# First matmul of an expert layer turned round: W1 as the stationary operand, from a copy made per tile, and a denser slot plan

## The chip, the cores and the metric

One NeuronCore of one Trainium2 chip runs the whole program. The metric is device time in microseconds (us). Engines: PE is TensorE (PEld its weight loads), DVE is VectorE, ACT is ScalarE, POOL is GpSimd, SP is SyncE, which here only issues DMAs. POOL issues the indirect DMAs (gather and scatter by row numbers).

## The reference

```python
# x: 16 x 256 tokens of 128 features; 8 experts, F = 512, top 2
x = x + 0.5 * moe(layernorm(x))            # first expert layer
x = x + linear_attention(layernorm(x))     # 16 heads of 8
x = x + 0.5 * moe(layernorm(x))            # same expert weights again

def moe(x):
    logits = x @ router_w + router_b
    scores, idx = top_k(logits, 2); gates = softmax(scores)
    # for each expert e: out += gate_e * (relu(x @ W1[e] + b1[e]) @ W2[e] + b2[e])
```

All matrices are float32.

## The kernel before, in words

The 4096 tokens are 32 blocks of 128, and 16 "units" (one batch row, two blocks each). Tokens are sorted by expert: POOL scatters each normalised row twice (one per chosen expert) into a region per expert in DRAM (`slot_rows`). SP then loads "tiles" of 128 rows that belong to one expert. There are four **phases** of SH = 39 tiles (156 in all): phases 0 and 1 are the first expert layer for the first and second half of the tokens, phases 2 and 3 the second layer. Below T(n) is the start of the first PE instruction of tile n; tiles 39, 78 and 117 open phases 1, 2 and 3.

For one tile: SP loads it (`load`, L311; 12 buffers); PE transposes it (`transpose_tile`, L717); ACT copies the result to SBUF (`xT`, L532); PE multiplies (`up`, L724: xT is stationary, 512 columns of W1 of the tile's expert move); ACT applies Relu (`hidden`, L536); PE transposes the result in four pieces (`transpose_hidden`, L730); ACT copies it (`copy_hT`, L540); PE multiplies by W2 (`down`, L739: four pieces of W2, each stationary, 128 columns of hT move); DVE adds b2 (`y`, L1077). In phases 0 to 2 SP stores the result (`store`, L315; it is issued eight tiles behind the load); in phase 3 POOL scatters it back to token order (`scatter_y`, L459).

Every float32 matmul is two passes in the trace (the counts of L724 and L739 are twice those in the code); a transpose is one.

All engines walk the same list of **slots**. A tile starts in its slot and its steps come in the following ones. In phases 1 and 2 the units run too: unit u starts in `UNIT_SLOT[u]`, two slots after the one before it, and takes 17 slots: combining the gathered expert outputs into X (DVE, after POOL's four gathers of that unit, L451), layernorm, attention, layernorm, router logits, choice of experts, and placement (`PLACE`, the 16th slot after its first), after which POOL scatters the unit's rows for the next phase (L402, one block in each slot, two DMAs).

SP's order is what matters at a change of phase. It goes through n = 0, 1, 2, ...; for each n it issues load(n) and then store(n - 8). Ahead of the first load of a phase it fills the ends of the regions (`fill_ends`, L302 and L303, nine DMAs) and waits for those and for all scatters of that phase. Ahead of each fourth tile it reads the four tiles' rows from a table into registers. POOL's gathers of a phase wait for all stores of the phase before.

Of the kernel before, what the change touches and what calls it, by code (L numbers as in the profile page):

```python
# [5 lines left out]
def build_macaron_block(nc, x, Wq, bq, Wd, bd, Wu, bu, Wo, bo, router_w, router_b, W1, b1, W2, b2, out):  # L6
# [12 lines left out]
    P = 128  # L19
# [5 lines left out]
    E, F = b1.shape  # L25
# [8 lines left out]
    HU = UNITS // 2  # L34
# [9 lines left out]
    GT = 4  # L44
    GROUPS = T // GT
    HG = GROUPS // 2
    GB, YB, YL = 12, 8, 4
    STORE_LAG = 8
    BIG = 3.0e38

# [11 lines left out]

    AFTER = 7
    TILE_SLOT, UNIT_SLOT = list(range(SH)), []
    for half in range(2):
        start = TILE_SLOT[-1] + 1
        UNIT_SLOT += [start + AFTER + 2 * u for u in range(HU)]
        free = [s for s in range(start, start + 2 * SH) if not (s >= start + AFTER and s < start + AFTER + 2 * HU and (s - start - AFTER) % 2 == 1)]  # L70
        TILE_SLOT += free[:SH]
    TILE_SLOT += range(TILE_SLOT[-1] + 1, TILE_SLOT[-1] + 1 + SH)
    TILE_IN = {s: n for n, s in enumerate(TILE_SLOT)}
# [20 lines left out]
    with ctx:  # L94
        def sb(name, shape, dt=fp32):
            return ctx.enter_context(nc.sbuf_tensor(name, shape, dt))

        def sem(name):
            return ctx.enter_context(nc.semaphore(name))
# [61 lines left out]

        xg = sb("xg", [P, GB, DW])
        xT = sb("xT", [P, 2, P])
        hb = sb("hb", [P, 2, F])
        xT0 = hb
        hT = sb("hT", [P, 2, F])
        yt = sb("yt", [P, YB, D])
        y_units = sb("y_units", [P, 2 * YL, PT, K, D])

# [29 lines left out]
        s_st = [sem(f"tile_stored{i}") for i in range(YB)]  # L199
        s_sc = [sem(f"tile_scattered{i}") for i in range(YB)]  # L200
        s_gT, s_xT, s_up = sem("tile_transposed"), sem("xT_ready"), sem("up_done")
        s_hb, s_hp, s_hT = sem("hidden"), sem("hidden_transposed"), sem("hT_ready")
        s_dn, s_y = sem("down_done"), sem("y_ready")
        s_yg = [sem(f"y_gathered{i}") for i in range(YL)]
        s_c0, s_c1 = sem("first_choice_added"), sem("second_choice_added")
# [53 lines left out]
        def _(sp):  # L259
# [46 lines left out]
            def load(n, row):  # L306
                wait(sp, s_gT, n - GB + 1)
                if n - GB >= 3 * SH:
                    m = n - GB
                    sp.wait_ge(s_sc[m % YB], 16 * scatters_of(m % YB, m + 1))  # L310
                sp.dma_start(xg[:, n % GB, :], xs[n // SH][bass.ds(row, P), :]).then_inc(s_ld[n % GB], 16)  # L311

            def store(n):
                sp.wait_ge(s_y, n + 1)
                sp.dma_start(ys[n // SH][n % SH * P:(n % SH + 1) * P, :], yt[:, n % YB, :]).then_inc(s_st[n % YB], 16)  # L315
# [12 lines left out]
            for n in range(TILES + STORE_LAG):  # L328
                if n < TILES:
                    phase, k = n // SH, n % SH  # L330
                    if k == 0:
                        fill_ends(phase)
                        sp.wait_ge(s_row, phase + 1)
                        sp.wait_ge(s_fill[phase], 16 * (E + 1))
                        sp.wait_ge(s_disp[phase], 16 * TH * K)
                    if k % 4 == 0:
                        in_rows = list(rows_of(sp, row0, phase, k, min(k + 4, SH)))
                    load(n, in_rows[k % 4])
                m = n - STORE_LAG
                if 0 <= m < 3 * SH:  # L340
                    store(m)
# [12 lines left out]
        def _(po):  # L354
# [108 lines left out]
            for s in range(TILE_SLOT[SH], SLOTS_ALL):  # L463
                for j in range(PT):
                    for u in unit_at(s, j - 3):
                        gather(0, u, j)
                for u in unit_at(s, RSTD_A):
                    rstd("a", u)
                for u in unit_at(s, RSTD_R):
                    rstd("r", u)  # L470
                for u in unit_at(s, PLACE):
                    if u % 2:
                        waiting += [(FIRST + u // 2, u // 2 * GT + i) for i in range(GT)]
                for g, t in waiting[:1]:
                    scatter(g, t, 0)
                    scatter(g, t, 1)
                waiting = waiting[1:]
                for n in tile_at(s, 5):
                    if n >= 3 * SH:
                        scatter_y(n)  # L480
                        m = n - 3 * SH - 1
                        if m >= 0 and m % 2 == 0 and m // 2 < TH:
                            gather(1, m // 2 // PT, m // 2 % PT)

        @block.scalar
        def _(act):
# [46 lines left out]

            def hidden(n):
                act.wait_ge(s_up, n + 1)
                A_.activation(hb[:, n % 2, :], bank[1][:, :], ACT.Relu).then_inc(s_hb, 1)  # L536

            def copy_hT(n):
                act.wait_ge(s_hp, n + 1)
                A_.activation(hT[:, n % 2, :], bank[2][:, :], ACT.Copy).then_inc(s_hT, 1)  # L540

            def normalise_a(u):
                N = norm["a"]
# [53 lines left out]


            for s in range(SLOTS_ALL):
                for n in tile_at(s, 3):  # L600
                    copy_hT(n)
                for u in unit_at(s, COPY_R):
                    copy_xT("r", u)
                for u in unit_at(s, COPY_A):
                    copy_xT("a", u)
                for u in unit_at(s, PARTS):
                    kv_parts(u)
                    q_parts(u)
                for u in unit_at(s, NORM_R):
                    normalise_r(u)  # L610
                for n in tile_at(s, 0):
                    copy_x(n)
                for n in tile_at(s, 1):
                    hidden(n)
                for u in unit_at(s, TO):
                    copy_oT(u)
                for u in unit_at(s, NORM_A):
                    normalise_a(u)
                for u in unit_at(s, LOGITS):
                    if u >= HU:  # L620
                        normalise_again(u)
                for half in (2, 3):
                    if s == UNIT_SLOT[(half - 1) * HU - 1] + PLACE + 1:
                        gates(half)

        @block.tensor
        def _(pe):
# [71 lines left out]
            pe.wait_ge(s_row, 2)  # L699
            for c in range(2, 4):  # L700
                pe.wait_ge(s_wraw[c], 16)
            pe.wait_ge(s_wc, 2)
            pe.wait_ge(s_fr, 2)

            expert = [None] * TILES
# [11 lines left out]
                M.transpose(bank[0][:, 0:P], xg[:, n % GB, 0:D], ident[:, :]).then_inc(s_gT, 1)  # L717

            def up(n):
                w = W1s[:, :, :].rearrange("p e f -> p (e f)")  # L720
                e, o = expert[n], bank[1][:, :]
                pe.wait_ge(s_xT, n + 1)
                wait(pe, s_hb, n)
                M.matmul(o, xT[:, n % 2, :], w[:, bass.ds(e * F, F)], start=True, stop=True).then_inc(s_up, 1)  # L724

            def transpose_hidden(n):
                pe.wait_ge(s_hb, n + 1)
                wait(pe, s_hT, n)
                for c in range(FC):
                    last = M.transpose(bank[2][:, c * P:(c + 1) * P], hb[:, n % 2, c * P:(c + 1) * P], ident[:, :])  # L730
                last.then_inc(s_hp, 1)

            def down(n):
                w = W2s[:, :, :].rearrange("p g d -> p (g d)")
# [104 lines left out]
            for s in range(SLOTS_ALL):  # L839
                for u in unit_at(s, CTX):  # L840
                    context(u)
                for u in unit_at(s, TO):
                    transpose_out(u)
                for u in unit_at(s, OZ):
                    out_z(u)
                for u in unit_at(s, LOGITS):
                    logits(u)
                for u in unit_at(s, PROJ):
                    project(u)
                for n in tile_at(s, 0):  # L850
                    transpose_tile(n)
                for n in tile_at(s, 1):
                    up(n)
                for n in tile_at(s, 0):
                    know_experts(n)
                for u in unit_at(s, QKV):
                    k_v(u)
                    query(u)
                for u in unit_at(s, TR_R):
                    transpose_r(u)  # L860
                for u in unit_at(s, TR_A):
                    transpose_a(u)
                for u in unit_at(s, RANK):
                    if u % 2:
                        second_ranks(u)
                for n in tile_at(s, 2):
                    transpose_hidden(n)
                for n in tile_at(s, 3):
                    down(n)
                for u in unit_at(s, PLACE):  # L870
                    if u % HU == HU - 1:
                        second_totals(u // HU)

        @block.vector
        def _(dv):
# [270 lines left out]
                dv.wait_ge(s_lgc, u + 1)  # L1146

            for s in range(SLOTS_ALL):
                for n in tile_at(s, 4):
                    y(n)  # L1150
                for u in unit_at(s, PLACE):
                    if u % 2:
# [4 lines left out]
                for u in unit_at(s, PLACE + 1):  # L1157
                    if u % HU == HU - 1:
# [1 line left out]
                        if u < HU:  # L1160
                            results(2)
                        gates(2 + u // HU)
                for n in tile_at(s, 3):
                    know_experts(n)
                for u in unit_at(s, CTX):
                    if u == 0:
# [12 lines left out]
                for u in unit_at(s, COMBINE):  # L1179
                    combine_gathered(0, u)  # L1180
                    statistics("a", u)
                for n in tile_at(s, 5):
                    m = n - 3 * SH - 4
                    if m >= 0 and m % 4 == 0 and m // 4 < HU:
                        combine_gathered(1, m // 4)
# [27 lines left out]
```

## Time and profile before

| | us |
|---|---|
| median of three runs (lowest, highest) | 580.71 (579.21, 582.46) |
| the profiled execution, its own time | 580.27 |
| span of its trace, first to last instruction | 578.5 |
| mean granted TensorE clock | 0.977 |
| PE busy, PEld busy | 476.5, 366.4 |
| DVE, ACT, POOL busy | 229.7, 299.5, 301.5 |
| DMA moved | 53.42 MB, 92 GB/s |

In the trace times are microseconds from the start of the span. A row of the timeline is: start, duration, engine, line, operation, output<-inputs, and in brackets how long the engine sat idle before it and what ended that. Several instructions of one line are merged in a row (x8), whose duration is theirs together. The end of a matmul in the trace is modelled, so starts are compared with starts.

### The profile page before, as it was taken

How to read it: one execution, taken by the hardware profiler on the slowest of the kernel's cores; microseconds unless marked ns; L12 is line 12 of the kernel's file. 1: busy time of each engine (PE TensorE's matmuls, PEld its weight loads, DVE VectorE, ACT ScalarE, POOL GpSimd, SP SyncE). 2: the span in 40 equal slices, each digit the busy share in tenths (PEclk: the TensorE clock that was granted, in tenths of full speed). 3: DMA queues.
4: the chain of work that ended last, by engine and by line, in shares of the span. 5: the costliest groups of instructions: out<-in, count | busy, mean ns of one | idle time of the engine just before them, and what ended most of it. 6: DMA issues, size and time to landing. Idle time of an engine off the chain costs nothing.

```text
span 578.5 us, 11052 instructions
## 1 busy us (share of the span) xinstructions
PE 476.5 (82%) x2947; PEld 366.4 (63%) x2947; DVE 229.7 (40%) x976; ACT 299.5 (52%) x721; POOL 301.5 (52%) x363
## 2 busy tenths in 40 slices
PE   3407399999999799989798978998989899988950
PEld 3406167777766678777576757776767676766740
DVE  6690701111114588544511358766451112121216
ACT  4205146556545577655444556876765465554520
POOL 5687677300017883357610678525672067777740
PEclk9999999999999899899989999999999999999995
DMA  8973324222334221013233332111334232222417
GB/s 213 283 243 95 90 79 117 79 58 61 90 94 104 62 65 33 30 56 91 84 105 83 97 80 64 38 29 50 88 97 122 73 79 75 74 75 77 116 36 206
DMA packets 73285, 53.42 MB, mean 92 GB/s; under 512 B 10594, under 2 KB 65928, under 8 KB 73228
## 3 DMA queue, kind: packets, MB, share of 16 engines
q1 hardware_dynamic: 64814, 35.67, 23.3%
q0 software_dynamic: 8416, 17.06, 10.0%
q8 instruction: 29, 0.48, 0.4%
q14 instruction: 26, 0.21, 0.1%
HBM read 28.12 MB, written 25.03 MB: 92 GB/s over the span
## 4 chain that ended last, share of the span: by engine, by line
PE 47%; POOL 19%; issue 10%; DVE 9%; DMA 8%; ACT 3%; SPq 3%; DVEq 1%; POOLq 0%; ACTq 0%
PE bank L739 14%; PE bank L724 13%; POOL y_units L451 12%; PE bank L730 6%; PE bank L647 3%; DMA y_units<-expert_rows,result_i 2%; POOL expert_rows_by_token L459 2%; DMA slot_rows<-fill 2%; DVE X L1097 2%; PE bank L717 2%; SPq L302 2%; POOL slot_rows L402 2%; PE bank L636 1%; POOL rs_a L437 1%; PE bank L761 1%
## 5 line engine op out<-in xcount | busy, mean ns | idle before, releaser
L739 PE MATMUL bank<-W2s,hT 128*128 x1248 | 168.5, 278 | 15.2 <-DVE yt L1077 12.3
L739 PEld LDWEIGHTS bank<-W2s,hT 128*128 128x128 f32 x1248 | 153.1, 193 | 19.4 <-issue 19.1
L724 PE MATMUL bank<-W1s,xT 128*128 x312 | 164.7, 610 | 0.7 <-ACT xT L532 0.7
L451 POOL DMA_INDIRECT y_units<-expert_rows,result_i x96 | 93.3, 972 | 120.3 <-DMA expert_rows<-yt 64.6
L402 POOL DMA_INDIRECT slot_rows<-XN,slot_i x128 | 126.3, 987 | 54.6 <-issue 36.2
L1077 DVE TENSOR_TENSOR yt<-bank,b_all 128x128 f32<-128x128 f32 x156 | 45.4, 291 | 259.6 <-PE bank L739 237.3
L536 ACT ACTIVATE hb<-bank 128x512 f32<-128x512 f32 x156 | 93.2, 598 | 89.2 <-PE bank L724 89.0
L730 PEld LDWEIGHTS bank<-ident,hb 128*128 128x128 f32 x624 | 76.8, 142 | 74.2 <-issue 72.1
L540 ACT ACTIVATE hT<-bank 128x512 f32<-128x512 f32 x156 | 92.4, 592 | 8.2 <-PE bank L730 7.6
L532 ACT ACTIVATE xT<-bank 128x128 f32<-128x128 f32 x156 | 43.3, 278 | 101.7 <-PE bank L717 100.9
L730 PE MATMUL bank<-ident,hb 128*128 128x128 f32 x624 | 94.7, 275 | 1.4 <-issue 1.2
L459 POOL DMA_INDIRECT expert_rows_by_token<-yt,xg x39 | 39.2, 1004 | 42.1 <-DVE yt L1077 33.9
L717 PE MATMUL bank<-ident,xg 128*128 128x128 f32 x156 | 44.0, 282 | 9.4 <-DMA xg<-slot_rows 5.9
L1097 DVE SCALAR_TENSOR_TENSOR X<-y_units,gate,X 128x128 f32<-128x128 f32 x128 | 39.4, 349 | 28.8 <-DMA y_units<-expert_rows,result_i 20.2
L724 PEld LDWEIGHTS bank<-W1s,xT 128*128 128x128 f32 x312 | 48.4, 196 | 2.1 <-issue 1.9
L636 PE MATMUL bank<-ident,XN 128*128 128x128 f32 x32 | 8.8, 429 | 26.1 <-ACT XN L493 26.1
L717 PEld LDWEIGHTS bank<-ident,xg 128*128 128x128 f32 x156 | 23.1, 148 | 10.9 <-DMA xg<-slot_rows 6.5
L437 POOL TENSOR_TENSOR rs_r<-ve_r,minus_half 128x2 f32<-128x2 f32 x16 | 11.6, 725 | 30.7 <-DVE ve_r L1090 30.5
L493 ACT ACTIVATE XN<-X,shift,rs 128x127 f32<-128x127 f32 x30 | 12.3, 481 | 27.0 <-POOL shift L392 27.0
L636 PEld LDWEIGHTS bank<-ident,XN 128*128 128x128 f32 x32 | 6.4, 233 | 26.5 <-ACT XN L493 18.6
L547 ACT ACTIVATE xn_a<-X,shift_a,rs_a 128x127 f32<-128x127 f32 x32 | 14.0, 487 | 12.9 <-POOL shift_a L439 12.8
L647 PEld LDWEIGHTS bank<-rw,hb 128*128 128x128 f32 x64 | 14.2, 328 | 6.5 <-ACT hb L499 6.5
(150 smaller groups left out, 464.7 us busy)
## 6 DMA issues: line engine op xcount, KB each, us to landing
xg<-slot_rows SPq DMA_DIRECT2D x156, 66.0 KB, 1.9
expert_rows<-yt SPq DMA_DIRECT2D x117, 64.0 KB, 1.6
slot_rows<-fill SPq DMA_DIRECT2D x32, 66.0 KB, 1.7
X<-in_L_attn_x_dram SPq DMA_DIRECT2D x8, 256.0 KB, 4.2
y_units<-in_L_ffn_W_dram SPq DMA_DIRECT2D x2, 1024.0 KB
slot_rows<-XN,slot_i POOLq DMA_INDIRECT x128
out_dram<-X SPq DMA_DIRECT2D x16, 128.0 KB, 2.7
y_units<-expert_rows_by_token SPq DMA_DIRECT2D x8, 256.0 KB, 5.6
```

The costliest lines, as they stand in the source:

```text
L402: G.indirect_dma_start(out=xs[phase], out_offset=bass.IndirectOffsetOnAxis(ap=slot_i[:, layer, t, k:k + 1], axis=0), in_=rows, in_offset=N ...
L451: G.indirect_dma_start(out=y_units[:, v % YL, j, k, :], out_offset=None, in_=ys[phase], in_offset=bass.IndirectOffsetOnAxis(ap=result_i[:, ...
L459: G.indirect_dma_start(out=y_tok, out_offset=bass.IndirectOffsetOnAxis(ap=xg[:, n % GB, D:D + 1].bitcast(i32), axis=0), in_=yt[:, n % YB, ...
L532: A_.activation(xT[:, n % 2, :], bank[0][:, 0:P], ACT.Copy).then_inc(s_xT, 1)
L536: A_.activation(hb[:, n % 2, :], bank[1][:, :], ACT.Relu).then_inc(s_hb, 1)
L540: A_.activation(hT[:, n % 2, :], bank[2][:, :], ACT.Copy).then_inc(s_hT, 1)
L717: M.transpose(bank[0][:, 0:P], xg[:, n % GB, 0:D], ident[:, :]).then_inc(s_gT, 1)
L724: M.matmul(o, xT[:, n % 2, :], w[:, bass.ds(e * F, F)], start=True, stop=True).then_inc(s_up, 1)
L730: last = M.transpose(bank[2][:, c * P:(c + 1) * P], hb[:, n % 2, c * P:(c + 1) * P], ident[:, :])
L739: last = M.matmul(o, hT[:, n % 2, c * P:(c + 1) * P], w[:, bass.ds(e * F + c * D, D)], start=(c == 0), stop=(c == FC - 1))
L1077: V.tensor_tensor(yt[:, n % YB, :], bank[4][:, 0:D], b2_all[:, bass.ds(expert[n] * D, D)], ALU.add).then_inc(s_y, 1)
L1097: V.scalar_tensor_tensor(xt, rows[:, j, k, :], gate[:, layer, k, u * PT + j:u * PT + j + 1], xt, ALU.mult, ALU.add).then_inc((s_c0, s_c1)[ ...
```

## The change

`up` uses W1 as the stationary operand: four pieces of 128 columns of W1, each loaded as weights, with the tile's 128 columns of xT moving. The result comes out already transposed (512 hidden features as four pieces of 128 partitions, in one PSUM bank), so `transpose_hidden` and its copy go, and Relu writes hT. The stationary operand is read from `w1t`, a copy of the tile's expert's W1 (128 partitions of 512 float32), which SP makes with a DMA from SBUF to SBUF, one per tile, into five buffers. That copy waits for the `up` of five tiles before. SP therefore also reads the tiles' experts from a table. `down`, `y` and `scatter_y` move one slot ahead. Of the 16 slots in which units start, four instead of eight are left without a tile, and the first unit starts nine instead of seven slots into the phase: a phase with units is 43 instead of 47 slots.

```diff
-    AFTER = 7
+    AFTER = 9
     for half in range(2):
         start = TILE_SLOT[-1] + 1
         UNIT_SLOT += [start + AFTER + 2 * u for u in range(HU)]
-        free = [s for s in range(start, start + 2 * SH) if not (s >= start + AFTER and s < start + AFTER + 2 * HU and (s - start - AFTER) % 2 == 1)]
+        free = [s for s in range(start, start + 2 * SH) if not (s >= start + AFTER and s < start + AFTER + 2 * HU and (s - start - AFTER) % 4 == 3)]
...
+            def copy_w1(n, e):
+                wait(sp, s_up, n - WB + 1)
+                sp.dma_start(w1t[:, n % WB, :], W1s[:, :, :].rearrange("p e f -> p (e f)")[:, bass.ds(e * F, F)]).then_inc(s_w1t[n % WB], 16)
...
                     if k == 0:
                         fill_ends(phase)
                         sp.wait_ge(s_row, phase + 1)
+                        sp.wait_ge(s_eid, phase + 1)
+                        if phase == 0:
+                            sp.wait_ge(s_wc, 2)
...
                     if k % 4 == 0:
                         in_rows = list(rows_of(sp, row0, phase, k, min(k + 4, SH)))
+                        experts = list(experts_of(sp, n))
                     load(n, in_rows[k % 4])
+                    copy_w1(n, experts[k % 4])
...
             def hidden(n):
                 act.wait_ge(s_up, n + 1)
-                A_.activation(hb[:, n % 2, :], bank[1][:, :], ACT.Relu).then_inc(s_hb, 1)
-
-            def copy_hT(n):
-                act.wait_ge(s_hp, n + 1)
-                A_.activation(hT[:, n % 2, :], bank[2][:, :], ACT.Copy).then_inc(s_hT, 1)
+                wait(act, s_dn, n - 1)
+                A_.activation(hT[:, n % 2, :], bank[1 + n % 2][:, :], ACT.Relu).then_inc(s_hT, 1)
...
             def up(n):
-                w = W1s[:, :, :].rearrange("p e f -> p (e f)")
-                e, o = expert[n], bank[1][:, :]
+                pe.wait_ge(s_w1t[n % WB], 16 * (n // WB + 1))
                 pe.wait_ge(s_xT, n + 1)
-                wait(pe, s_hb, n)
-                M.matmul(o, xT[:, n % 2, :], w[:, bass.ds(e * F, F)], start=True, stop=True).then_inc(s_up, 1)
-
-            def transpose_hidden(n):
-                pe.wait_ge(s_hb, n + 1)
-                wait(pe, s_hT, n)
+                wait(pe, s_hT, n - 1)
                 for c in range(FC):
-                    last = M.transpose(bank[2][:, c * P:(c + 1) * P], hb[:, n % 2, c * P:(c + 1) * P], ident[:, :])
-                last.then_inc(s_hp, 1)
+                    last = M.matmul(bank[1 + n % 2][:, c * P:(c + 1) * P], w1t[:, n % WB, c * P:(c + 1) * P], xT[:, n % 2, :], start=True, stop=True)
+                last.then_inc(s_up, 1)
...
                 for n in tile_at(s, 2):
-                    transpose_hidden(n)
-                for n in tile_at(s, 3):
                     down(n)
```

In DVE's list `y` moves from `tile_at(s, 4)` to `tile_at(s, 3)`, and in POOL's `scatter_y` from `tile_at(s, 5)` to `tile_at(s, 4)`.

## Rows read from the trace of the kernel before

**Rows 1.** Timeline of PE, one tile's period in phase 0.

```profile
112.06 1.06 PE L739 MATMUL bank<-W2s,hT 128*128 x8
112.95 0.27 PE L717 MATMUL bank<-ident,xg 128*128 128x128 f32 x1
113.06 1.02 PE L724 MATMUL bank<-W1s,xT 128*128 x2
113.92 0.60 PE L730 MATMUL bank<-ident,hb 128*128 128x128 f32 x4
114.36 1.06 PE L739 MATMUL bank<-W2s,hT 128*128 x8
```

**Rows 2.** Groups by line: count, busy us, mean ns, idle before, its releaser.

```profile
L739 PEld LDWEIGHTS bank<-W2s,hT 128*128 128x128 f32 x1248 | 153.1, 193 | 19.4 <-issue 19.1
...
L540 ACT ACTIVATE hT<-bank 128x512 f32<-128x512 f32 x156 | 92.4, 592 | 8.2 <-PE bank L730 7.6
```

**Rows 3.** Stretches: each engine's busy us, then granted clock, DMA share, GB/s.

```profile
12.00:16.00 4.00, 3.31 (x17) 2.59 (x15) 3.03 (x17) 2.12 (x5) 0.28 (x2) 1.00 1.07 222
...
77.00:150.00 73.00, 73.00 (x480) 56.63 (x479) 9.02 (x31) 43.36 (x95) 22.97 (x28) 1.00 0.29 79
```

**Rows 4.** Timeline of SP's queue around the change from phase 0 to 1.

```profile
148.08 0.33 SPq L315 DMA_DIRECT2D expert_rows<-yt  x1
...
158.64 0.35 SPq L311 DMA_DIRECT2D xg<-slot_rows  x1
159.04 0.42 SPq L315 DMA_DIRECT2D expert_rows<-yt  x1
159.66 0.34 SPq L311 DMA_DIRECT2D xg<-slot_rows  x1
...
162.05 0.43 SPq L315 DMA_DIRECT2D expert_rows<-yt  x1
163.57 0.34 SPq L311 DMA_DIRECT2D xg<-slot_rows  x1
...
168.62 0.43 SPq L315 DMA_DIRECT2D expert_rows<-yt  x1
```

**Rows 5.** PE: transposes of tiles 34, 39, 53, 68, 78 and 117.

```profile
147.45 0.27 PE L717 MATMUL bank<-ident,xg 128*128 128x128 f32 x1
...
160.47 0.33 PE L717 MATMUL bank<-ident,xg 128*128 128x128 f32 x1 [1.35 <-DMA xg<-slot_rows]
...
222.51 0.27 PE L717 MATMUL bank<-ident,xg 128*128 128x128 f32 x1
...
279.90 0.27 PE L717 MATMUL bank<-ident,xg 128*128 128x128 f32 x1
...
309.68 0.33 PE L717 MATMUL bank<-ident,xg 128*128 128x128 f32 x1 [2.10 <-DMA xg<-slot_rows]
...
454.15 0.33 PE L717 MATMUL bank<-ident,xg 128*128 128x128 f32 x1 [2.48 <-DMA xg<-slot_rows]
```

**Rows 6.** Timeline of POOL: gathers and scatters that open or close a stretch.

```profile
171.38 0.98 POOL L451 DMA_INDIRECT y_units<-expert_rows,result_i  x1 [64.56 <-DMA expert_rows<-yt]
...
217.30 0.95 POOL L451 DMA_INDIRECT y_units<-expert_rows,result_i  x1 [0.30 <-issue]
...
281.36 0.95 POOL L402 DMA_INDIRECT slot_rows<-XN,slot_i  x1 [1.31 <-DVE slot_i L932]
...
290.26 0.95 POOL L402 DMA_INDIRECT slot_rows<-XN,slot_i  x1 [0.30 <-issue]
...
468.30 0.99 POOL L451 DMA_INDIRECT y_units<-expert_rows,result_i  x1 [0.30 <-issue]
...
559.79 0.98 POOL L459 DMA_INDIRECT expert_rows_by_token<-yt,xg  x1 [0.86 <-DVE yt L1077]
```

**Rows 7.** Timeline of PE: a pass group behind a wait in phase 1.

```profile
288.69 1.89 PE L739 MATMUL bank<-W2s,hT 128*128 x8 [2.55 <-DVE yt L1077]
```

**Rows 8.** DMA issues: count, median us from issue to landing.

```profile
y_units<-expert_rows,result_i POOLq DMA_INDIRECT x96, 2.6
```

More of the change, by code:

```diff
@@ L46, in build_macaron_block @@
     HG = GROUPS // 2
-    GB, YB, YL = 12, 8, 4
+    GB, WB, YB, YL = 12, 5, 8, 4
     STORE_LAG = 8
@@ L163, in build_macaron_block @@
         xT = sb("xT", [P, 2, P])
-        hb = sb("hb", [P, 2, F])
-        xT0 = hb
+        w1t = sb("w1t", [P, WB, F])
         hT = sb("hT", [P, 2, F])
+        xT0 = hT
         yt = sb("yt", [P, YB, D])
@@ L201, in build_macaron_block @@
         s_gT, s_xT, s_up = sem("tile_transposed"), sem("xT_ready"), sem("up_done")
-        s_hb, s_hp, s_hT = sem("hidden"), sem("hidden_transposed"), sem("hT_ready")
+        s_hT = sem("hT_ready")
+        s_w1t = [sem(f"tile_W1_copied{i}") for i in range(WB)]
         s_dn, s_y = sem("down_done"), sem("y_ready")
@@ L477, in _ @@
                 waiting = waiting[1:]
-                for n in tile_at(s, 5):
+                for n in tile_at(s, 4):
                     if n >= 3 * SH:
@@ L599, in _ @@
             for s in range(SLOTS_ALL):
-                for n in tile_at(s, 3):
-                    copy_hT(n)
                 for u in unit_at(s, COPY_R):
@@ L701, in _ @@
                 pe.wait_ge(s_wraw[c], 16)
-            pe.wait_ge(s_wc, 2)
             pe.wait_ge(s_fr, 2)
@@ L866, in _ @@
                 for n in tile_at(s, 2):
-                    transpose_hidden(n)
-                for n in tile_at(s, 3):
                     down(n)
@@ L1148, in _ @@
             for s in range(SLOTS_ALL):
-                for n in tile_at(s, 4):
+                for n in tile_at(s, 3):
                     y(n)
@@ L1162, in _ @@
                         gates(2 + u // HU)
-                for n in tile_at(s, 3):
+                for n in tile_at(s, 2):
                     know_experts(n)
@@ L1181, in _ @@
                     statistics("a", u)
-                for n in tile_at(s, 5):
+                for n in tile_at(s, 4):
                     m = n - 3 * SH - 4
```

## The prediction

> **What bounds the kernel now.** I read first the page's slices, which show PE nearly full from the start of the tiles to the end, then PE's timeline, then SP's and POOL's around the changes of phase.
>
> In phase 0 PE does nothing but tiles, back to back [rows 1]: from one `down` to the next 114.36 - 112.06 = 2.30 us, made of `down` 0.89 (8 passes), tile transpose 0.11, `up` 0.86 (2 passes) and the four hidden transposes 0.44, start to start. So phase 0 is PE-bound, and a tile costs what PE's instructions cost.
>
> At a change of phase PE waits for a load: 1.35, 2.10 and 2.48 us [rows 5]. SP's queue shows why: between store(30) at 148.08 and load(39) at 158.64 it does the nine fills and their waits [rows 4], 10.56 us, about as long as PE needs for the tiles already loaded.
>
> In phase 1 POOL sets the pace of the units: from 171.38 to 218.25 its gathers (and the small layernorm work between them) follow each other [rows 6], and the last unit's first slot, T(53) = 222.51, comes 4.26 us after the last of them [rows 5, 6]. From there the plan has 16 slots with 15 tiles to that unit's placement at T(68) = 279.90: 57.4 us.
>
> Phase 3 is POOL's: from 468.30 it issues the remaining 69 gathers and scatters, each some 1.0 us with 0.30 between, almost to 560.77 [rows 6]. At 1.30 us each they are 89.7 us; PE's 39 tiles at 2.30 are the same 89.7.
>
> **The tile.** The four transposes go (0.44 us of PE), and ACT's copy of 592 ns [rows 2]; ACT was not the bound, so the latter is worth nothing by itself. `up` becomes four matmuls of 128 moving columns, the form of `down`, whose eight passes take 0.89 [rows 1]; so `up` grows from 0.86 to 0.89. A tile costs PE 0.11 + 0.89 + 0.89 = 1.89 us, 0.41 less. The Relu of 0.6 us between `up` and `down` lies beside the 0.89 of the previous tile's `down`, the next transpose and the next `up`; without that cover it would stand on the path at 0.6 a tile.
>
> One rule speaks against the exchange. Four of `down`'s short matmuls take 0.89 us where one long one takes 0.86 [rows 1]: the short form is no dearer per column here. The Trainium skill (TensorE: Matmul & The Clock Gate, section Back-to-back issue gap) gives some 81 ns per matmul with 128 columns against 131 with 512 in a stream of loads and matmuls, so four short ones would cost 2.5 times one long one. By it `up` would take 2.13 us and the tile 3.13. The trace does not agree.
>
> **The copies.** Each tile gets a DMA of 128 x 512 x 4 = 262,144 bytes. No copy from SBUF to SBUF is in this trace. Phase 0's own traffic takes a DMA share of 0.29, so 0.29 x 2.30 = 0.67 us of all 16 engines a tile [rows 3]. In the slowest full stretch, the loads at 12 to 16 us, 222 GB/s were moved; at that rate a copy takes 1.18 us, together 1.85 of 1.89. It just fits; the other end is a copy that is free. I take it as hidden, since those loads have short rows and the copy has rows of 2 KB, and five buffers let a copy run some four slots (7 us) ahead.
>
> **SP.** Now three issues a tile. Load to store is 0.40 us, store to load 0.61, with a table read 1.52 instead of 0.61, so 0.91 for a read [rows 4]. The copy costs 0.40 to 0.61; I take 0.55, as its address comes from a register. A saturated round is then 1.56 us, plus two reads in every fourth: 2.0 us a tile. That is not above 1.89 by much, but it matters where SP must catch up.
>
> **Phase 0.** T(34) = 147.45 - 34 x 0.41 = 133.5. SP reaches the fills later relative to PE: copy(38) waits for `up` of tile 33, which ends about 1.15 us after T(34). Then copy 0.55, the 10.56 from store(30) to load(39) [rows 4], one more table read 0.91, landing 1.83 (158.64 to 160.47): T(39) = T(34) + 15.0 = 148.5, against 160.47. Gain 12.0. Without the wait it would be 5 x 1.89 = 9.45 after T(34), so PE now stands 5.6 us.
>
> **Phase 1.** store(38) is issued seven rounds, one pair of reads and a load and copy after load(39): 10.9 + 1.8 + 1.0 = 13.7 us. The first gather follows a store by 171.38 - 168.62 = 2.76 [rows 4, 6], so it comes at T(39) + 13.7 + 2.76 - 1.83 = T(39) + 14.6 (10.9 before). POOL's gathers are untouched: 46.9, then 4.3 to the last unit's first slot. The 16 slots to its placement again hold 15 tiles: 57.4 - 15 x 0.41 = 51.2. After placement the plan has 4 slots left instead of 10, so the dispatch is late next: T(68) to the last scatter's end was 291.21 - 279.90 = 11.3; as POOL needs 10.1 us for eight scatters and the slots are faster, 0.6 of backlog joins; landing 2.6, as a gather's [rows 8]; two table reads and the check of the waits 2.0; load 1.9: 18.4. Sum 14.6 + 46.9 + 4.3 + 51.2 + 18.4 = 135.4, against 309.68 - 160.47 = 149.2. Gain 13.8, less 1.8: after 2.55 us of standing `down` took 1.89 instead of 1.06 [rows 7], and the `up` behind it the same; the granted clock was at its lower level there, and the new stand of 5.6 us will bring that. So 12.0.
>
> **Phase 2** was 454.15 - 309.68 = 144.5. I use phase 1's sum, 135.4 + 1.8: gain 7.3.
>
> **Phase 3.** store(116) is late as store(38) is, so the gathers start at T(117) + 14.6; then 69 x 1.30 = 89.7: the last scatter ends at T(117) + 104.3, against 560.77 - 454.15 = 106.6. Gain 2.3. PE's 16 us of tile time saved here lie beside POOL and are worth nothing. The end (reload, combine, store) stays.
>
> Sum: 12.0 + 12.0 + 7.3 + 2.3 = 33.6. The profiled execution took 580.27 (the median is 580.71), so 547. About 0.5% is what a measurement of this kernel can tell from no change.
>
> **Rivals.**
> (a) Denser than I take it: SP reads and issues faster when it is not backed up, so the gathers start no later than before (3 x 3.7 = 11 us), the stands stay too short to drop the clock (3.6), and the dispatch hides a few us more at two changes: some 527. For it: SP's issues of 0.33 us outside bursts. Against: the burst after a change of phase is just where it counts.
> (b) The last unit's 16 slots do not shrink, because the chain of its own steps sets them: 2 x 6.15 more, 559. For it: the `down` that waited for DVE [rows 7]. Against: 15 tiles at 2.30 are 35 of the 57 us.
> (c) SP becomes the pacer: a copy costs it 1.0 us, so 2.45 a round at the phase starts, and 2.17 in phase 0 with its cheaper reads. Then 7 x 0.45 = 3.2 at three starts, 34 x 0.28 = 9.5 in phase 0, and some 5 for the lead lost before the fills: 570 or so.
> (d) Slower: the copies fill the DMA engines. With 0.67 us of other traffic a tile this decides from 1.63 us a copy, 161 GB/s. At 130 GB/s a copy takes 2.02 and a tile 2.69: 0.39 x 39 = 15 in phase 0, and a few us in phase 3, where the scatters share the engines: about 600. Against: 222 GB/s in the worst stretch.
> (e) Also slower: the weights pace the short passes. At 193 ns a load [rows 2], eight are 1.54 us, the tile 2.54: 0.24 x 39 = 9.4 more in each of phases 0 to 2 and the later dispatch on top, about 614. Against: `down` starts a pass each 0.11 us with the same loads. By the rule of the Trainium skill's page above the tile would be 3.13, and the time longer still.
>
> **Chances.** My forecast 0.48, (a) 0.17, (b) 0.15, (c) 0.12, (d) 0.06, (e) 0.02. The first four are faster, but (c)'s upper end reaches no change (0.02): faster 0.90, same 0.02, slower 0.08. The range holds the forecast, (a), (b) and most of (c): 524 to 568. The likeliest case alone, by SP's issue cost (0.40 to 0.61) and the landings, is 539 to 555.
>
> **What the profile will show.** Right: T to T in phase 0 at 1.89 us; `up` with eight passes starting 0.11 apart; a stand of some 5 us before tile 39 and one of some 8 before tiles 78 and 117, each followed by passes at the lower clock; first gather about 14 us after T(39); phase 3 from T(117) to the last scatter 102 to 106 us, with POOL without gaps. Wrong: `up` waiting for a copy throughout phase 0 (d), SP without idle time there (c), or spacings of 0.19 us in `up` (e).

## The result, and the profile after

The changed kernel takes 572.09 us (median of four runs, 570.34 to 574.01), the kernel before in the same job 580.39 (579.21 to 582.46): the ratio is 0.9845 with a 95% interval of [0.9804, 0.9886]. It became faster, by 8 us where I forecast 34. The profiled execution took 574.01 us with a span of 570.9 and a mean granted clock of 0.939 (0.977 before).

One correction to the description of the kernel before: in `down` a piece of hT is loaded as weights and 128 columns of W2 move, not the other way round. The form, eight passes of 128 columns, and its price are as stated.

The page after: PE's busy time, the slices of PE and of its granted clock (40 of 14.3 us), three groups (count, busy us, mean ns, then the idle time before and what ended it), and the DMA issues of SP (count, KB each).

```profile
PE 433.2 (76%) x3259; PEld 409.1 (72%) x3259; DVE 228.6 (40%) x976; ACT 220.9 (39%) x565; POOL 302.1 (53%) x363
...
PE   3407399998388798899859889889993969867850
...
PEclk9999999999878999998987999999997889999985
...
L738 PE MATMUL bank<-W2s,hT 128*128 x1248 | 177.3, 287 | 30.2 <-DVE yt L1074 27.2
...
L729 PE MATMUL bank<-xT,w1t 128*128 128x128 f32 x1248 | 177.6, 289 | 0.0
...
L722 PE MATMUL bank<-ident,xg 128*128 128x128 f32 x156 | 45.8, 294 | 33.7 <-DMA xg<-slot_rows 30.0
...
w1t<-W1s SPq DMA_DIRECT2D x156, 256.0 KB
xg<-slot_rows SPq DMA_DIRECT2D x156, 66.0 KB, 1.9
expert_rows<-yt SPq DMA_DIRECT2D x117, 64.0 KB
```

PE's busy time shrank from 476.5 to 433.2 us, less than the 156 x 0.41 = 64 of the lighter tile: `down`, whose work did not change, grew from 168.5 to 177.3 us, at a mean granted clock of 0.939 instead of 0.977. The kernel kept only 8 of those 43 us. `up` never waits (0.0), so no copy was too slow for it. The transposes wait for loads: 30.0 us (5.9 before). PE's and the clock's slices show dips at the three changes of phase.

PE's timeline after, first a tile of phase 0, then T(21), then the change to phase 1:

```profile
76.40 0.27 PE L722 MATMUL bank<-ident,xg 128*128 128x128 f32 x1
76.51 1.06 PE L729 MATMUL bank<-xT,w1t 128*128 128x128 f32 x8
77.41 1.06 PE L738 MATMUL bank<-W2s,hT 128*128 x8
78.30 0.27 PE L722 MATMUL bank<-ident,xg 128*128 128x128 f32 x1
...
109.80 0.33 PE L722 MATMUL bank<-ident,xg 128*128 128x128 f32 x1 [0.90 <-DMA xg<-slot_rows]
...
136.81 0.27 PE L722 MATMUL bank<-ident,xg 128*128 128x128 f32 x1
...
143.65 0.27 PE L722 MATMUL bank<-ident,xg 128*128 128x128 f32 x1
...
145.55 0.27 PE L722 MATMUL bank<-ident,xg 128*128 128x128 f32 x1
...
158.56 0.48 PE L722 MATMUL bank<-ident,xg 128*128 128x128 f32 x1 [10.95 <-DMA xg<-slot_rows]
158.83 1.92 PE L729 MATMUL bank<-xT,w1t 128*128 128x128 f32 x8
```

Against [rows 1] a tile goes from 2.30 to 78.30 - 76.40 = 1.90 us where it is fed, with `up` at 0.90 start to start. The five transposes below that tile are T(21), T(34), T(37), T(38) and T(39). From T(21) on PE waits for a load now and then (four times, 2.6 us in all), and T(20) = 106.84 to T(38) is 2.15 us a tile. Against [rows 5], T(39) gained 1.9 us, not 12: PE stands 10.95 us there, and 1.35 before. After that stand the first `up` takes 1.92 instead of 1.06.

The same two places in SP's queue after (L312 load, L317 copy, L321 store):

```profile
97.68 0.33 SPq L312 DMA_DIRECT2D xg<-slot_rows  x1
98.15 0.49 SPq L317 DMA_DIRECT2D w1t<-W1s  x1
98.69 0.59 SPq L321 DMA_DIRECT2D expert_rows<-yt  x1
99.46 0.33 SPq L312 DMA_DIRECT2D xg<-slot_rows  x1
...
107.41 1.62 SPq L321 DMA_DIRECT2D expert_rows<-yt  x1
...
143.44 0.49 SPq L317 DMA_DIRECT2D w1t<-W1s  x1
143.98 0.59 SPq L321 DMA_DIRECT2D expert_rows<-yt  x1
145.37 5.66 SPq L303 DMA_DIRECT2D slot_rows<-fill  x8
...
156.73 0.35 SPq L312 DMA_DIRECT2D xg<-slot_rows  x1
...
163.20 0.59 SPq L321 DMA_DIRECT2D expert_rows<-yt  x1
166.20 0.34 SPq L312 DMA_DIRECT2D xg<-slot_rows  x1
```

A round of three issues takes 99.46 - 97.68 = 1.78 us, with nothing between them that SP waits for; when the two table reads fall into it, 2.76 to 3.63 in phase 0, and in phase 1 the distance from store to load alone is 3.00. Now and then a single issue takes over 1.5 (107.41). From the load at 101.25 to that at 141.19 there are 18 rounds: 2.22 us a tile, against PE's 1.89. Between 82 and 145 us no copy waits for an `up`. When copy(38) is issued, at 143.44, PE is about to begin tile 37: the lead is one tile, where it was four before (store(30) at 148.08 after T(34) = 147.45, [rows 4, 5]).

Stretches after, read as [rows 3]: phase 0, the opening of phase 1, and the 16 slots from the last unit's first slot, T(59), to its placement at T(74).

```profile
68.00:150.00 82.00, 75.99 (x639) 74.26 (x639) 13.83 (x52) 33.42 (x77) 29.75 (x35) 1.00 0.65 207
150.00:165.00 15.00, 6.44 (x39) 6.44 (x40) 0.47 (x2) 1.93 (x5) 0.00 (x0) 0.66 0.50 155
226.79:283.56 56.77, 52.05 (x394) 49.30 (x393) 31.06 (x148) 27.10 (x74) 28.05 (x37) 0.94 0.42 133
```

In POOL's timeline, against [rows 6], the first gathers of phases 1 and 3 and the last scatter:

```profile
176.13 0.98 POOL L462 DMA_INDIRECT y_units<-expert_rows,result_i  x1 [69.40 <-DMA expert_rows<-yt]
...
459.24 0.99 POOL L462 DMA_INDIRECT y_units<-expert_rows,result_i  x1 [6.14 <-issue]
...
553.01 0.98 POOL L470 DMA_INDIRECT expert_rows_by_token<-yt,xg  x1 [0.86 <-DVE yt L1074]
```

The first gather came at T(39) + 17.6 (10.9 before), so 4.8 us later than before in absolute time, although PE had less to do.

### The profile page after: what moved, and what is told of

Read it like the earlier page. It is cut to its first block, busy times and chain, and to the rows that moved or that the text cites. A ratio compares the mean times of both kernels' runs of the same rounds, so it can differ in the third digit from the quotient of the medians.

```text
span 570.9 us, 11722 instructions
## 1 busy us (share of the span) xinstructions
PE 433.2 (76%) x3259; PEld 409.1 (72%) x3259; DVE 228.6 (40%) x976; ACT 220.9 (39%) x565; POOL 302.1 (53%) x363
## 4 chain that ended last, share of the span: by engine, by line
PE 39%; POOL 25%; issue 12%; DMA 10%; DVE 7%; SPq 4%; ACT 2%; DVEq 0%; POOLq 0%
POOL y_units L462 13%; PE bank L738 12%; PE bank L729 12%; POOL slot_rows L413 6%; POOL expert_rows_by_token L470 4%; DMA xg<-slot_rows 3%; PE bank L653 3%; DMA y_units<-expert_rows,result_i 2%; DVE X L1094 2%; PE bank L722 2%; PE bank L642 1%; PE bank L816 1%; POOL rs_a L448 1%; PE bank L760 1%; DMA expert_rows<-yt 1%
## 5 line engine op out<-in xcount | busy, mean ns | idle before, releaser
L738 PE MATMUL bank<-W2s,hT 128*128 x1248 | 177.3, 287 | 30.2 <-DVE yt L1074 27.2
L738 PEld LDWEIGHTS bank<-W2s,hT 128*128 128x128 f32 x1248 | 161.3, 201 | 37.3 <-issue 35.9
L729 PE MATMUL bank<-xT,w1t 128*128 128x128 f32 x1248 | 177.6, 289 | 0.0
L729 PEld LDWEIGHTS bank<-xT,w1t 128*128 128x128 f32 x1248 | 164.4, 205 | 0.0
L722 PE MATMUL bank<-ident,xg 128*128 128x128 f32 x156 | 45.8, 294 | 33.7 <-DMA xg<-slot_rows 30.0
L555 ACT ACTIVATE xn_a<-X,shift_a,rs_a 128x127 f32<-128x127 f32 x32 | 14.0, 487 | 14.5 <-POOL shift_a L450 14.5
L653 PEld LDWEIGHTS bank<-rw,hT 128*128 128x128 f32 x64 | 14.2, 328 | 6.5 <-ACT hT L510 6.5
L760 PE MATMUL bank<-wkv,xT_a 128*128 128x256 f32 x64 | 16.9, 386 | 2.2 <-issue 2.2
L653 PE MATMUL bank<-rw,hT 128*128 128x8 f32 x64 | 14.8, 363 | 4.1 <-ACT hT L510 4.1
L564 ACT ACTIVATE XN<-X,shift_r,rs_r 128x127 f32<-128x127 f32 x32 | 14.2, 501 | 4.7 <-POOL shift_r L450 4.7
```

Source lines behind the costliest of these rows:

```text
L653: last = M.matmul(bank[2 + g % 2][:, i * E:(i + 1) * E], xT0[:, q % 2, j * P:(j + 1) * P], rw[:, :], start=True, stop=True)
L729: last = M.matmul(bank[1 + n % 2][:, c * P:(c + 1) * P], w1t[:, n % WB, c * P:(c + 1) * P], xT[:, n % 2, :], start=True, stop=True)
L738: last = M.matmul(o, hT[:, n % 2, c * P:(c + 1) * P], w[:, bass.ds(e * F + c * D, D)], start=(c == 0), stop=(c == FC - 1))
L760: last = M.matmul(bank[7][:, j * 2 * D:(j + 1) * 2 * D], N["xT"][:, u % 2, j * P:(j + 1) * P], wkv[:, :, :].rearrange("p s d -> p (s d)"), ...
```

## The experiments

The theory after the result: SP's queue paces the kernel, because a copy lengthens its round. Rivals: the copies' bytes load the DMA engines; the copy's wait for a buffer holds up the queue; the slot plan rather than the tile made the difference. Every kernel was timed in three rounds; ratios are to the kernel before in the same job, with 95% intervals. In the edits `...` stands for what is left out.

**Copies of 8 columns** (the five buffers are filled once, with expert 0's W1; 32 instead of 2048 bytes a partition, same number of issues and waits; so this kernel leaves out most of each tile's own W1).

```diff
-sp.dma_start(w1t[:, n % WB, :], ...[:, bass.ds(e * F, F)])
+sp.dma_start(w1t[:, n % WB, 0:8], ...[:, bass.ds(e * F, 8)])
...
-                pe.wait_ge(s_w1t[n % WB], 16 * (n // WB + 1))
+                pe.wait_ge(s_w1t[n % WB], 16 * (n // WB + 2))
```

> Each tile's copy of W1 keeps its issue, its waits and its table read, but moves 8 columns (32 bytes per partition) instead of 512; the five buffers are filled once with expert 0's W1 ahead of phase 0, so the result is not the reference's. Theory A (SP's rounds of three issues and two table reads pace the kernel): nothing to gain, 566 to 574 us, T(38) still near 145.5 and 13 us from T(38) to T(39). Theory B (the bytes of the copies crowd the DMA engines and delay loads and stores): near the forecast, 545 to 552 us, T(39) near 149. Theory C (the wait of a copy for the up of five tiles before holds SP): as A, 566 to 574.

Measured: 563.96, ratio 0.972 [0.9671, 0.9769]. Fewer bytes are worth 8 us: more than theories A and C allowed, far less than B. SP's round is the same 1.78 (98.75 - 96.97), and so is T(39) within 1.1 us. From its timeline of SP:

```profile
95.09 1.70 SPq L321 DMA_DIRECT2D expert_rows<-yt  x1
96.97 0.33 SPq L312 DMA_DIRECT2D xg<-slot_rows  x1
97.44 0.49 SPq L317 DMA_DIRECT2D w1t<-W1s  x1
97.98 0.59 SPq L321 DMA_DIRECT2D expert_rows<-yt  x1
98.75 0.33 SPq L312 DMA_DIRECT2D xg<-slot_rows  x1
```

**No copies** (nor SP's reads of the experts; every tile uses expert 0's W1).

```diff
...
-                        experts = list(experts_of(sp, n))
...
-                    copy_w1(n, experts[k % 4])
...
-                pe.wait_ge(s_w1t[n % WB], 16 * (n // WB + 1))
+                pe.wait_ge(s_w1t[n % WB], 16)
```

> No copy and no read of the experts' table by SP; the five buffers hold expert 0's W1 throughout, so the result is not the reference's. This is the price of all that the copies bring. Theory A, B and C all expect a gain; by the old distance of SP's queue, T(39) at 144 to 146 and the whole near 540 (532 to 548). If it stays above 560, the copies are not the cause at all, and it is the slot plan or PE's new form.

Measured: 528.26, ratio 0.910 [0.9057, 0.9144]. That is 44 us below the changed kernel and 36 below the one with short copies, and a little more than I expected. T(39) is 144.14.

**Stores from ACT's queue** instead of SP's (the added lines stand in ACT's list), in the slot in which the result is ready.

```diff
-                m = n - STORE_LAG
-                if 0 <= m < 3 * SH:
-                    store(m)
...
+                for n in tile_at(s, 3):
+                    if n < 3 * SH:
+                        store(n)
```

> The stores of the tiles' results are issued from ScalarE's DMA queue, one slot after y's inputs are ready, instead of from SP; all else as changed, the result is the reference's. Theory A: SP's round falls from 1.79 us to some 1.2 plus reads of 1.2 to 2.2 in every fourth, 1.5 to 1.75 a tile, below PE's 1.89: T(38) near 141, T(39) near 149, gathers start near 11 us after T(39), whole 542 to 552. Theory B: same bytes, so 566 to 574. Theory C: the wait stays, so SP reaches the fills no earlier than the up of tile 33, T(39) near 149, and the rest as A less the gathers: 550 to 560.

Measured: 541.73, ratio 0.9365 [0.9311, 0.9419]: 30 us from moving 117 issues, with all copies in place. In ACT's timeline the queue's issue (ACTq) runs beside Relu, as here:

```profile
86.14 0.60 ACT L541 ACTIVATE hT<-bank 128x512 f32<-128x512 f32 x1 [0.62 <-PE bank L729]
86.15 0.33 ACTq L545 DMA_DIRECT2D expert_rows<-yt  x1
87.14 0.28 ACT L536 ACTIVATE xT<-bank 128x128 f32<-128x128 f32 x1 [0.40 <-PE bank L722]
```

SP reaches the fills at 134.65 instead of 145.37, and T(39) is 147.03. Now SP does wait for PE: between 82 and 135 us 15 copies wait for an `up`, 8.1 us in all.

**Nine buffers** instead of five for the copies.

```diff
-    GB, WB, YB, YL = 12, 5, 8, 4
+    GB, WB, YB, YL = 12, 9, 8, 4
```

> Nine instead of five buffers for the copies of W1, all else as changed. Theory A: SP has no idle time in phase 0 to use, 566 to 573 us and T(39) still near 158; a few us in phases 1 and 2 where it did wait. Theory B: 566 to 574. Theory C: SP runs ahead by nine tiles, T(39) near 146, whole 545 to 558.

Measured: 572.41, ratio 0.988 [0.9832, 0.9928], no difference from the changed kernel. The wait for a buffer is not what holds SP here.

**Both**: stores from ACT's queue and nine buffers (the two edits above).

> Stores from ScalarE's queue as in the run before, and nine buffers for the copies. With the stores off SP, its idle time is the wait of a copy for the up of five tiles before. If that wait is what now holds SP ahead of the fills, T(39) moves from 147 to 142 to 143 and the whole to 532 to 538; if it is not, nothing moves: 539 to 545. The changes to phases 2 and 3 wait for the dispatch and move in neither case.

Measured: 537.9, ratio 0.9301 [0.9231, 0.9372]. The interval overlaps that of the stores alone, so the time doesn't settle a difference; the trace does at the change of phase: T(38) at 140.92, and T(39) at 142.81 without a wait, against 147.03.

```profile
140.92 0.27 PE L722 MATMUL bank<-ident,xg 128*128 128x128 f32 x1
...
142.81 0.27 PE L722 MATMUL bank<-ident,xg 128*128 128x128 f32 x1
```

Its stretches (phase 0, and the 16 slots to the last placement):

```profile
78.00:132.00 54.00, 54.00 (x486) 53.97 (x486) 8.43 (x29) 24.92 (x58) 22.36 (x27) 1.00 0.82 261
203.52:257.61 54.09, 49.89 (x393) 47.53 (x392) 31.34 (x149) 27.10 (x74) 27.43 (x37) 0.97 0.36 117
```

PE is busy for 54.00 of 54.00 us beside 261 GB/s of DMA, with 30 copies among them: the transfers don't hold up a tile there.

**Both, with the old slot plan.**

```diff
-    AFTER = 9
+    AFTER = 7
...
-        free = [... (s - start - AFTER) % 4 == 3)]
+        free = [... (s - start - AFTER) % 2 == 1)]
```

> The run above with the slot plan of before (first unit seven slots into the phase, every second of the 16 slots without a tile, 47 slots a phase). Theory P1 (the dense plan leaves only four slots behind the last placement, so the dispatch stands on the path, some 9 us at each of two changes): the stands before tiles 78 and 117 fall under 3 us, whole 515 to 528. Theory P2 (the dense plan fills PE while POOL paces the units, and that is worth more): whole 540 to 550.

Measured: 537.69, ratio 0.9243 [0.9162, 0.9324]: the same time as with the new plan, which neither P1 nor P2 had expected. With SP relieved the two plans differ by nothing that these runs can tell.

**The changed kernel with the old plan** (the same edit, on the changed kernel).

> The changed kernel with the slot plan of before, nothing else. SP still makes three issues and two reads a tile, so phase 0 stays as it is (T(39) 157 to 159). P1: some 5 to 15 us faster than the changed kernel, 557 to 567, less than with the stores moved as SP is late at the changes of phase anyway. P2: 575 to 585.

Measured: 590.88, ratio 1.0182 [1.0111, 1.0252]. The new tile alone, copies and all, makes the kernel slower by 10 us (6 to 15 by the interval), which lies above both expectations.

**The kernel before with the new plan** (the opposite edit on the kernel before).

> The kernel before with the new slot plan alone (first unit nine slots in, every fourth slot without a tile); the tile is computed as before. Phase 0 unchanged, T(39) 160.5. P1: the dispatch is exposed behind the last placement at two changes, partly paid by fuller slots: 580 to 592. P2: 560 to 575.

Measured: 563.04, ratio 0.9724 [0.9665, 0.9783]. The plan alone is worth 17 us, more than the whole change. Its 16 slots to the last placement, T(59) to T(74):

```profile
226.91:280.79 53.88, 52.92 (x355) 42.56 (x354) 31.35 (x148) 35.03 (x89) 27.75 (x35) 1.00 0.22 63
```

**Reads only**: SP reads the experts, but issues no copies (expert 0's W1 throughout).

```diff
...
-                    copy_w1(n, experts[k % 4])
...
-                pe.wait_ge(s_w1t[n % WB], 16 * (n // WB + 1))
+                pe.wait_ge(s_w1t[n % WB], 16)
```

> The changed kernel without the copies, but SP still reads the tiles' experts from the table; the buffers hold expert 0's W1 throughout, so the result is not the reference's. Without copy and read it was 528, with a copy of 32 bytes and the read 564. If the issue of the copy (some 0.55 us a tile, and the store behind it slower) is what fills SP's round, 528 to 540; if the second table read is (0.5 to 1 us in every fourth), 550 to 562.

Measured: 530.43, ratio 0.9125 [0.9065, 0.9185]: by the medians the second table read costs 2 us, which the intervals do not tell from nothing, and only where SP has time to spare. Without the copy the store behind it takes 0.33 again, not 0.59, and SP has idle time:

```profile
97.29 0.33 SPq L312 DMA_DIRECT2D xg<-slot_rows  x1
98.67 0.33 SPq L321 DMA_DIRECT2D expert_rows<-yt  x1
99.18 0.33 SPq L312 DMA_DIRECT2D xg<-slot_rows  x1
```

**The kernel before, with copies** (issued, and waited for by `up`, which still multiplies with W1 itself).

```diff
...
                     load(n, in_rows[k % 4])
+                    copy_w1(n, experts[k % 4])
...
+                pe.wait_ge(s_w1t[n % WB], 16 * (n // WB + 1))
```

> The kernel before with the copies added: SP issues them and reads the experts as in the changed kernel, and up waits for them, but computes as before from W1 itself. The price of the copies alone. By SP's round of 1.79 us and reads it is 2.1 a tile in phase 0, under PE's 2.30, so phase 0 costs nothing but SP reaches the fills later, T(39) 162 to 166; in the later phases 2.34 a tile, so gathers start 4 to 6 us later three times: whole 592 to 604. If copies hurt only where tiles are short, 578 to 586.

Measured: 607.83, ratio 1.0476 [1.0431, 1.052]: the copies, bytes and issues together, cost 27 us where they bring nothing, more than I expected. The first gather comes at T(39) + 17.0, as in the changed kernel (+ 17.6), instead of + 10.9.

**The kernel before, with the new plan and stores from ACT's queue.**

> The kernel before with the new slot plan and with the stores issued from ScalarE's queue, tile computed as before. Against the run with nine buffers (538) this is the worth of the new tile once SP is free. PE's 0.41 us a tile counts fully in phase 0 (16 us) and little elsewhere: 550 to 558. If it comes out under 545, the new tile is worth hardly anything even then.

Measured: 565.34, ratio 0.9739 [0.9694, 0.9785], as with the plan alone (563.04), and above the 550 to 558 that I expected. Moving the stores is worth 30 us only where copies fill SP's queue.

**Both, with the units two slots earlier** (`AFTER = 7`, the new pattern of empty slots kept), so that two more tiles follow the last placement.

> The run with stores from ScalarE's queue and nine buffers, with the first unit seven instead of nine slots into the phase (every fourth of the 16 slots still free, 43 slots). If the chain from the first gather to the dispatch sets phases 1 and 2, two more slots behind the last placement hide some of the dispatch: 526 to 533. If the units only wait for their gathers longer: 536 to 542.

Measured: 529.05 (527.77 to 533.22), ratio 0.9131 [0.9075, 0.9188]. This is the fastest kernel with all of the computation in it, 43 us below the changed kernel, and within 1 us of the one without copies (which still has `AFTER = 9`). T(39) to T(78) is 130.1 us, against 132.3 with `AFTER = 9`. The time is in the range that I gave for a better hidden dispatch, but that is not where it was won: from the placement to T(78) it takes 18.4 us, against 17.5, and the 16 slots ahead of the placement 51.46, against 54.09. By the medians the new pattern of empty slots is then worth 9 us at `AFTER = 7` (537.69 to 529.05, with intervals that just overlap), and `AFTER = 9` takes that away.

What the medians say together, in us:

| tile, stores | old plan | new plan |
|---|---|---|
| before, SP stores | 580.4 | 563.0 |
| before, ACT stores | not run | 565.3 |
| new, SP stores | 590.9 | 572.1 |
| new, ACT stores, nine buffers | 537.7 | 537.9 |

Down the column of the new plan, the new tile costs 9 us with the stores in SP's queue and brings 27 with them in ACT's. The theory stands: of the 44 us between the changed kernel and the one without copies, taken off in this order, 8 go with the bytes, about 34 with the copies' issues and waits (563.96 against 530.43; the wait for a buffer alone was worth nothing), 2 with the reads.

## Why the prediction was wrong

The terms of the sum against the trace, in us (the profiled execution, whose own time is 574.01):

| term | predicted | measured |
|---|---|---|
| T(34) | 133.5 | 136.8 |
| T(34) to T(39) | 15.0 | 21.8 |
| T(39) to the first gather | 14.6 | 17.6 |
| gathers, to T(59) | 51.2 | 50.7 |
| T(59) to T(74) | 51.2 | 56.8 |
| T(74) to T(78) | 18.4 | 16.9 |
| lower clock behind the stand | 1.8 | in the rows above |
| phase 2 | 137.2 | 140.7 |
| T(117) to its first gather | 14.6 | 18.1 |
| gathers and scatters to the end of the last | 89.7 | 94.8 |
| the rest | 19.5 | 20.0 |
| sum | 546.7 | 574.0 |

**The tile** was right: 1.89 us, `up` in eight passes 0.11 apart, Relu under cover. So rival (e), the weight loads as pacer, was wrong, and with it the estimate of 2.13 us from the Trainium skill (TensorE: Matmul & The Clock Gate, section Back-to-back issue gap): measured, `up` takes 0.90.

**The copies' transfer** was right too: `up` waited for none, and 261 GB/s went beside a full PE. Rival (d) did not happen. It isn't free: the bytes cost 8 us by the medians. In the two profiled executions, 5.2 us apart, 1.1 lie ahead of T(39), 2.7 in the 16 slots of phase 1 and 1.1 behind the last scatter; by what path is not shown.

**SP's round is the term that was mis-sized.** I took 0.55 for the copy and a saturated round of 1.56, rival (c) took 1.0 for the copy. Before, a saturated round was 0.40 + 0.61 = 1.01 [rows 4], now it is 1.78, so a copy costs the queue 0.77: 0.49 of its own and a store that takes 0.59 behind it instead of 0.33 to 0.43. The two reads mostly cost less than I took in phase 0 (2.76 - 1.78 = 0.98 instead of 1.82) and more later (3.00 - 0.78 = 2.2); and four stores between 82 and 131 us took 1.0 to 1.6.

**The step that failed** stands in phase 0: "copy(38) waits for `up` of tile 33". It takes for granted that SP waits for PE. My own 2.0 us a tile was already above PE's 1.89, and I wrote that it was "not above 1.89 by much" and then let SP keep its full lead. It ran at 2.22, so it lost about 0.3 us a tile; by tile 21 the lead was used up, PE went at SP's pace, and at the fills the lead was one tile, not four or five. PE then waited through nearly all of the fills (10.95 us, where I had 5.6). This is 10.1 of the 27.3 us that were missing. Rival (c) describes it, with 2.17 a tile and about 570 us; I gave it 0.12. That its total comes so near is in part luck: it has 14.5 us for phase 0, not 10.1, and nothing for the 16 slots and the end of phase 3, where another 10.7 went. The runs show the step by taking issues off SP: T(39) goes from 158.56 to 147.03, and with nine buffers to 142.81.

**The first gathers** of phases 1 and 3 missed for the same reason, by 3.0 and 3.5 us: they wait for store(38) and store(116) (issued 2.95 and 3.23 us ahead of them), which stand behind seven rounds of 1.78, the dear reads and one slow issue each.

**The 16 slots to the last placement** did not shrink by 15 x 0.41: 56.8, against 57.4 before. Rival (b) had forecast that, but not for its reason: under the old plan the new tile takes the stretch (there T(53) to T(68)) to 51.53, nearly all of my 6.15. What failed is "again hold 15 tiles". Fifteen tiles start in it under either plan, but the slots just ahead of it are fuller under the new one, and their `up` and `down` fall into it. The rows are the stretch before, with the new tile under the old plan, and with the units two slots earlier; then PE's passes of `down` in it, before and after (eight a tile).

```profile
222.51:279.90 57.39, 52.86 (x341) 41.83 (x340) 30.98 (x147) 34.05 (x87) 28.97 (x38) 0.97 0.20 58
227.83:279.36 51.53, 48.69 (x378) 45.74 (x377) 31.34 (x148) 26.60 (x74) 27.40 (x37) 0.97 0.42 133
203.90:255.36 51.46, 48.68 (x394) 46.02 (x393) 31.48 (x149) 27.10 (x74) 27.37 (x37) 1.00 0.42 136
...
L739 PE MATMUL bank<-W2s,hT 128*128 x104 | 14.0, 278 | 1.5 <-DVE yt L1077 1.5
...
L738 PE MATMUL bank<-W2s,hT 128*128 x120 | 16.9, 286 | 1.2 <-DVE yt L1074 1.0 <-issue 0.2
```

So 14 `up` with their transposes and 13 `down` became 15 `up` and 15 `down`, by [rows 1] 2.9 us less for PE and not 6.15, and at a clock of 0.94 instead of 0.97 PE's busy time went only from 52.86 to 52.05. With SP relieved the stretch takes 54.09, PE being busy for 49.89 of it; the old tile under the new plan takes 53.88, PE being busy for 52.92. Why it is 54.09 with `AFTER = 9` and 51.46 with 7, for the same passes, was not taken apart and stays open; `down` waits for `y` for only 0.6 us in it.

**The dispatch** was right: 16.9 us, somewhat less than my 18.4. It is late next, as I had put it. Two more tiles as cover for it, in the last experiment, did not make it shorter (18.4).

**Phase 3** was wrong in its end: it took 94.8 us, and not 89.7, from the first gather on. The 89.7 was short of its own rows: 468.30 to 560.77 [rows 6] is 92.5, so the gain of 2.3 that I credited came from that alone. POOL was to issue without gaps, but its last scatters wait for `y`, before (0.86 us at 559.79) as after (2.37 us at 549.21, 0.86 at 553.01). The end of phase 3 depends on tiles after all.

**Where the 8 us come from** my sum does not say plainly. Behind the placement it goes from 29.8 us to 18.4 in phase 1, and alike in phase 2; that is the plan's doing, six slots fewer (15.7 with the old tile under the new plan), and it came (16.9 and 18.3). The plan alone is worth 17 us. What did not come is the tile's part: as its copies are issued here, it costs 9 to 10.

## What to carry to other kernels

When a change adds an issue to an in-order queue, work out the queue's saturated round with everything in it and compare it with the period of the engine it feeds; if it is longer by any amount, multiply by the number of rounds since the last stop, for that is the lead that will be missing at the next one; once the lead is used up, the engine goes at the queue's pace. An issue can be moved to a queue with room (here ACT's: 30 us for 117 stores), which shows at once whether bytes or issues are the price. Two edits made together should be run one at a time: here one alone was better than both, and the other alone was a loss until the queue was relieved.

## What the runs showed of the hardware that was not expected

- The issue time of a DMA on SP depends on the one ahead of it: a store takes 0.59 us right behind a copy, 0.42 right behind a load [rows 4], 0.33 after idle time, and the copy 0.49 whether it moves 32 or 2048 bytes a partition. Why is not shown.
- Single issues of 1.0 to 1.7 us come up 11 to 24 us apart in SP's saturated queue in phase 0, with short copies too.
- 30 copies of 256 KB from SBUF to SBUF in 54 us, with loads, stores and POOL's scatters beside them, gave 261 GB/s at a DMA share of 0.82, above the 222 GB/s at 1.07 of [rows 3]. The Trainium skill (DMA: Bandwidth & Descriptors, section Rules for kernel authors) says that spreading DMAs over the issuing engines brings no bandwidth and only saves the sequencer's issue time. On the issue time the runs agree: here it was worth 30 of 572 us. On the bandwidth no run here can tell.
